# Window attention with its bias multiplied in on TensorE, maxima in two parts, and new orders of the work

**Trace summary.** The page is one execution under the profiler, slowest core; times in us unless marked ns, Lnnn a source line. Parts: engine busy times, 40 slices in busy tenths (PEclk is TensorE's granted clock), DMA queues, the critical chain, the costliest instruction groups (busy, mean ns, idle before and its releaser), DMA issues. The chain is left out here.

```text
span 219.1 us, 4653 instructions; the slowest of 8 cores (211.4 to 219.1 us)
## 1 busy us (share of the span) xinstructions
PE 176.0 (80%) x1854; PEld 123.9 (57%) x1854; DVE 125.4 (57%) x347; ACT 107.7 (49%) x182; POOL 34.9 (16%) x119
## 2 busy tenths in 40 slices
PE   8439875677856687697998998875978999999994
PEld 2216443566634364397895655431554677688783
DVE  3695899556664524642348876992761993234221
ACT  2334989254326151124424553358659665852720
POOL 3530000026021000342122000000010015311310
PEclk9955999855999959958999999998899999999999
DMA  6828200000000000000000000000000000000000
GB/s 140 262 83 209 93 1 3 0 3 3 3 3 1 1 0 0 0 3 0 3 0 0 3 0 0 3 0 0 3 1 3 1 0 3 0 11 10 2 19 18
DMA packets 3041, 4.87 MB, mean 22 GB/s; under 512 B 1214, under 2 KB 2252, under 8 KB 3020
## 3 DMA queue, kind: packets, MB, share of 16 engines
q1 hardware_dynamic: 2728, 4.18, 7.1%
q10 hardware_dynamic: 292, 0.39, 0.5%
HBM read 4.27 MB, written 0.31 MB: 21 GB/s over the span
## 5 line engine op out<-in xcount | busy, mean ns | idle before, releaser
L931 DVE TENSOR_REDUCE nmax_c<-ps 128x4 f32<-128x1024 f32 x18 | 21.6, 1221 | 10.9 <-PE ps L1341 10.7
L1341 PE MATMUL ps<-stacks_t 64*64 64x64 bf16 (+1 forms) x432 | 17.7, 233 | 10.9 <-ACT prob L1289 3.2
L1341 PEld LDWEIGHTS ps<-stacks_t 64*64 64x64 bf16 (+1 forms) x432 | 8.5, 113 | 23.3 <-issue 10.3
L1431 PE MATMUL ps<-identb,stacks 128*128 128x128 bf16 x216 | 18.0, 243 | 3.3 <-ACT stacks_t L1146 2.2
L1289 ACT ACTIVATE prob<-ps 128x1024 f32<-128x1024 f32 x18 | 17.7, 1029 | 4.9 <-PE ps L1341 4.9
L1431 PEld LDWEIGHTS ps<-identb,stacks 128*128 128x128 bf16 x216 | 15.4, 111 | 7.4 <-issue 4.3
L1341 PE MATMUL ps<-turned_x,we 128*128 128x256 f32 x72 | 19.0, 390 | 0.0
L1341 PE MATMUL ps<-we,hidden 128*128 128x96 f32 x144 | 18.0, 278 | 0.0
L1341 PEld LDWEIGHTS ps<-we,hidden 128*128 128x128 f32 x144 | 16.8, 192 | 1.1 <-issue 1.0
L1319 ACT ACTIVATE hidden<-ps 128x512 f32<-128x512 f32 x18 | 10.6, 598 | 11.0 <-PE ps L1341 11.0
L1341 PEld LDWEIGHTS ps<-conv,xpp 128*128 128x128 f32 x108 | 15.5, 234 | 0.5 <-POOL xpp L542 0.4
(11 more groups left out here) (246 smaller groups left out, 331.7 us busy)
## 6 DMA issues: line engine op xcount, KB each, us to landing
we<-in_we SPq DMA_DIRECT2D x1, 768.0 KB, 5.6
sample<-in_sample SPq DMA_DIRECT2D x1, 672.0 KB, 9.2
we<-in_we SPq DMA_DIRECT2D x1, 576.0 KB, 7.5
conv<-in_conv SPq DMA_DIRECT2D x1, 545.0 KB, 8.1
hidden<-in_ffn SPq DMA_DIRECT2D x1, 530.0 KB, 6.2
hy<-bt_scratch SPq DMA_DIRECT2D x8, 42.4 KB
x_all<-in_x SPq DMA_DIRECT2D x3, 96.0 KB, 3.1
out<-u_hid SPq DMA_DIRECT2D x3, 96.0 KB, 1.6
```

The source lines that it names most:

```text
L931: v.tensor_reduce(dst, src, AX.X, ALU.max, negate=True).then_inc(sem("c_mx"), 1)
L1341: return m.matmul(o, l, r, start=start, stop=stop)
L1431: ins = m.transpose(psb[:, t, cols(p)], two, identb[:])
```

**Timings so far.**

- median of 3 runs: 220.79 us (219.41 to 222.77)
- the profiled execution: 220.84 us, span 219.1 us on the slowest core; 211.4 to 216.4 us on the others
- TensorE busy: 176.0 us (80% of the span)
- VectorE busy: 125.4 us (57%)
- ScalarE busy: 107.7 us (49%)
- GpSimd busy: 34.9 us (16%)
- mean granted clock of TensorE, this core: 0.907
- the same, the other cores: 0.921 to 0.929

**Computes.**

```python
# block 1: window attention, 12 heads of 8 channels, windows of 64 tokens
qn = q / max(norm(q), 1e-12); kn = k / max(norm(k), 1e-12)
attn = (qn @ kn.T) * exp(min(logit_scale, log(100))) + bias      # bias = 16 * sigmoid(table)
attn = softmax(attn + mask); x = x + (attn @ v) @ proj_w.T + proj_b
# block 2: two layers with sign weights, a quantization by each group's largest value, and a gelu
# block 3: offsets by convolution, bilinear sampling, attention over all 256 tokens
attn = softmax((q @ k.T) * HC ** -0.5); x = x + (attn @ v) @ w_o + b_o
# block 4: 4 experts, 2 chosen per token
```

**Modification.** The bias is no longer exponentiated and multiplied into the probabilities; for each of four banks an identity matrix is multiplied with it on TensorE (float32, 384 columns) and the turned scores are added into the same bank. The negated maximum is stacked in two bf16 parts in place of three, in both attentions. The inverse norms take eight operations in place of ten, by other polynomials. The identity is sent in a transfer of its own ahead of the rest of its pack, and the table and its weights are sent from the other queue. All plans and the numbers of idle-time products are written anew. The core of the diff:

```diff
-WARM = {"a_tk.0": 2, "a_stt0.0": 3, "a_s0.1": 4, "a_pv0.0": 4, "a_ont.1": 3, "a_x2t.1": 2, "gam1.2": 1, "w2m.0": 5,
-        "gam2.2": 6, "yt.1": 6, "c_conv.0": 1, "c_s0.1": 4, "c_stt0.0": 2}
+WARM = {"a_xt.1": 7, "a_s1.1": 4, "a_x2t.1": 2, "a_x2t.2": 3, "gam1.2": 3, "w2m.0": 6, "gam2.2": 6, "yt.1": 13, "c_s0.1": 1,
+        "c_stt0.0": 3, "c_ont.0": 4, "c_stt3.1": 1}
...
+    ident=(("ident", P, (P,)),),
+    first=(("wqkv", P, (3 * C,)), ("lscale", P, (2, TILES, HEADS)), ("maskc", P, (2 * TILES, PADCOLS))),
...
-                for _ in range(3):
-                    own.link(v.tensor_tensor(nt[:], y, y, ALU.mult))
-                    own.link(v.scalar_tensor_tensor(nt[:], nt[:], -0.5, s, ALU.mult, ALU.mult))
-                    own.link(v.scalar_tensor_tensor(y, nt[:], 1.5, y, ALU.add, ALU.mult))
-                v.tensor_tensor(y, y, lscale[:].rearrange("p a t h -> p (a t h)"), ALU.mult).then_inc(sem("a_rn"), 1)
+                own.link(v.tensor_tensor(nt[:], y, y, ALU.mult))
+                own.link(v.tensor_tensor(nt[:], nt[:], s, ALU.mult))
+                own.link(v.scalar_tensor_tensor(nt[:], nt[:], -10.0 / 3, nt[:], ALU.add, ALU.mult))
+                own.link(v.scalar_tensor_tensor(y, nt[:], 5.0, y, ALU.add, ALU.mult))
+                own.link(v.tensor_tensor(nt[:], y, y, ALU.mult))
+                own.link(v.scalar_tensor_tensor(nt[:], nt[:], -0.5 * CUBIC * CUBIC, s, ALU.mult, ALU.mult))
+                own.link(v.scalar_tensor_tensor(y, nt[:], 1.5, y, ALU.add, ALU.mult))
+                v.scalar_tensor_tensor(y, y, CUBIC, lscale[:].rearrange("p a t h -> p (a t h)"), ALU.mult, ALU.mult).then_inc(sem("a_rn"), 1)
...
                 own.link(v.tensor_copy(stacks[:, i, 0, :, TOP], n))
-                own.link(v.tensor_tensor(r, n, stacks[:, i, 0, :, TOP], ALU.subtract))
-                own.link(v.tensor_copy(stacks[:, i, 0, :, TOP + 1], r))
-                return v.tensor_tensor(stacks[:, i, 0, :, TOP + 2], r, stacks[:, i, 0, :, TOP + 1], ALU.subtract)
+                return v.tensor_tensor(stacks[:, i, 0, :, TOP + 1], n, stacks[:, i, 0, :, TOP], ALU.subtract)
...
-            def a_pb(i, u):
-
-                if i == 0 and u == 0:
-                    dve.wait_ge(sem("tables"), 8)
-                dve.wait_ge(*at("a_exp", i, u + 1))
-                half = prob_a[:, i % 2, 2 * u:2 * u + 2]
-                v.tensor_tensor(half, half, biast[:, 2 * u:2 * u + 2].rearrange("p s t g n -> p s (t g n)"), ALU.mult).then_inc(sem("a_pb"), 1)
...
-            def bias_exp(i):
-
-                act.wait_ge(sem("weights"), 4 + 2 * GROUPS)
-                b = biast[:].rearrange("p s t g n -> p (s t g n)")
-                a.activation(b, b, ACT.Exp).then_inc(sem("tables"), 1)
...
             def a_stt(i, u):
 
                 banks.take([4 + 2 * u, 5 + 2 * u], "a_exp", i, u + 1)
-                warm(f"a_stt{u}.{i}", 4 + 2 * u)
+                if i == 0 and u == 0:
+                    pe.wait_ge(sem("weights"), 4 + 2 * GROUPS)
+                for s in range(2 * u, 2 * u + 2):
+                    mm(ps[:, 4 + s, 0:TILES * HG * WIN], ident[:], biast[:, s].rearrange("p t g n -> p (t g n)"), True, False)
                 if u == 0:
                     pe.wait_ge(*at("a_q2", i))
                 for g in range(HG):
                     for t in range(TILES):
-                        ins = window_scores(g, t, u, stacks_t[:, i, 1], stacks_t[:, i, 0])
+                        ins = window_scores(g, t, u, stacks_t[:, i, 1], stacks_t[:, i, 0], False)
                 ins.then_inc(sem("a_st"), 1)
...
-                    pe.wait_ge(*at("a_pb", i))
+                    pe.wait_ge(*at("a_exp", i))
```

More of the change, by code:

```diff
@@ L80 @@
 MAGIC = 1597463007.0
+CUBIC = 0.375
 STRIP_OF = (0, 1, 2, 3, 2, 3)
@@ L85 @@
 PLAN_PE = """
[L86 to L97, removed]
@@ L98 @@
-c_dn1.2 c_dn2.2 c_up4.2 c_up5.2 c_dn3.2 c_dn4.2 c_dn5.2
+a_xt.0 table_0.0 a_qkv.0 table_1.0 sums_1.0 a_xt.1 a_tk.0 sums_2.0 a_qkv.1 a_tq.0 table_2.0 a_s0.0 conv_weights.0 a_s1.0 a_xt.2
+a_qkv.2 a_nm.0 a_stt0.0 a_tk.1 a_stt1.0 a_tq.1 a_pv0.0 a_s0.1 a_s1.1 a_pv1.0 a_osel.0 a_nm.1 a_stt0.1 a_ont.0 a_tk.2 a_proj.0
+a_tq.2 a_stt1.1 a_s0.2 a_x2t.0 bias_turn.0 a_s1.2 a_y1.0 a_pv0.1 a_pv1.1 a_nm.2 a_osel.1 a_stt0.2 a_ont.1 a_stt1.2 a_proj.1
+a_pv0.2 a_pv1.2 a_osel.2 a_ont.2 a_x2t.1 a_proj.2 a_y1.1 a_x2t.2 a_y1.2 gam1.2 w2m.0 w2m.1 w2m.2 gam2.2 yt.0 yt.1 c_xt.0 c_q.0
@@ new lines @@
+yt.2 c_conv.0 c_xt.1 c_tq.0 c_xt.2 c_q.1 c_tt.0 c_offs.0 c_conv.1 c_conv.2 c_tt.1 c_sel0.0 c_offs.1 c_tt.2 c_sel1.0 c_sel2.0
+c_offs.2 c_sm.0 c_sel0.1 c_kv.0 c_sel1.1 c_sel2.1 c_tq.1 c_sel0.2 c_sm.1 c_sel1.2 c_tk.0 c_sel2.2 c_s0.0 c_s1.0 c_kv.1 c_q.2
+c_s2.0 c_s3.0 c_sm.2 c_s4.0 c_tk.1 c_s5.0 c_s0.1 c_s1.1 c_q2.0 c_stt0.0 c_stt1.0 c_stt2.0 c_tq.2 c_stt3.0 c_pv0.0 c_stt4.0
+c_stt5.0 c_pv1.0 c_s2.1 c_s3.1 c_pv2.0 c_s4.1 c_osel.0 c_s5.1 c_kv.2 c_ont.0 c_q2.1 c_proj.0 c_stt0.1 c_stt1.1 c_tk.2 c_stt2.1
@@ new lines @@
+c_stt3.1 c_x3t.0 c_pv0.1 c_stt4.1 c_up0.0 c_stt5.1 c_pv1.1 c_s0.2 c_s1.2 c_pv2.1 c_up1.0 c_gate.0 c_s2.2 c_s3.2 c_up2.0 c_osel.1
+c_up3.0 c_s4.2 c_ont.1 c_up4.0 c_proj.1 c_up5.0 c_s5.2 c_dn0.0 c_dn1.0 c_q2.2 c_x3t.1 c_dn2.0 c_stt0.2 c_stt1.2 c_gate.1 c_up0.1
+c_stt2.2 c_up1.1 c_stt3.2 c_pv0.2 c_stt4.2 c_stt5.2 c_dn3.0 c_pv1.2 c_pv2.2 c_dn4.0 c_osel.2 c_up2.1 c_dn5.0 c_ont.2 c_up3.1
+c_proj.2 c_up4.1 c_dn0.1 c_dn1.1 c_up5.1 c_x3t.2 c_dn2.1 c_gate.2 c_up0.2 c_dn3.1 c_dn4.1 c_dn5.1 c_up1.2 c_up2.2 c_dn0.2
@@ L99 @@
+c_up3.2 c_dn1.2 c_dn2.2 c_up4.2 c_up5.2 c_dn3.2 c_dn4.2 c_dn5.2
 """
 PLAN_ACT = """
[L102 to L109, removed]
@@ L110 @@
-c_h4.1 c_h5.1 c_x3c.2 c_h0.2 c_h1.2 c_ge.2 c_h2.2 c_h3.2 c_h4.2 c_h5.2
+a_xnt.0 lscale_exp.0 table_0.0 a_sq.0 table_1.0 a_hi.0 a_mid.0 a_xnt.1 a_kt.0 a_sq.1 a_qt.0 table_2.0 a_hi.1 a_xnt.2
+conv_weights.0 a_mid.1 signs_1.0 a_sq.2 a_exp0.0 a_kt.1 a_exp1.0 a_qt.1 a_hi.2 a_ot.0 a_mid.2 a_oc.0 a_kt.2 a_exp0.1 a_qt.2
+a_exp1.1 a_x2c.0 bias_put.0 a_y1c.0 a_ot.1 a_oc.1 a_exp0.2 a_exp1.2 a_ot.2 a_oc.2 a_x2c.1 a_y1c.1 a_x2c.2 a_y1c.2 signs_2.0
+gelu_table.0 gelus.2 b_y2.0 b_y2.1 b_y2.2 c_xnt.0 c_xp.0 c_qh.0 c_qm.0 c_xnt.1 c_xp.1 c_qt.0 c_tg.0 c_qh.1 c_th.0 c_xnt.2 c_xp.2
@@ new lines @@
+c_qm.1 c_tg.1 c_hy0.0 c_hy1.0 c_tg.2 c_th.1 c_th.2 c_xsc.0 c_hy0.1 c_hy1.1 c_kh.0 c_km.0 c_qt.1 c_hy0.2 c_hy1.2 c_xsc.1 c_kt.0
+c_kh.1 c_qh.2 c_km.1 c_xsc.2 c_kt.1 c_qm.2 c_exp0.0 c_exp1.0 c_exp2.0 c_exp3.0 c_exp4.0 c_exp5.0 c_qt.2 c_ot.0 c_kh.2 c_km.2
+c_oc.0 c_exp0.1 c_exp1.1 c_kt.2 c_x3c.0 c_exp2.1 c_exp3.1 c_exp4.1 c_exp5.1 c_h0.0 c_ot.1 c_h1.0 c_h2.0 c_h3.0 c_oc.1 c_h4.0
+c_h5.0 c_ge.0 c_x3c.1 c_exp0.2 c_exp1.2 c_exp2.2 c_ge.1 c_exp3.2 c_exp4.2 c_exp5.2 c_h0.1 c_ot.2 c_h1.1 c_oc.2 c_h2.1 c_h3.1
@@ L111 @@
+c_h4.1 c_x3c.2 c_h5.1 c_ge.2 c_h0.2 c_h1.2 c_h2.2 c_h3.2 c_h4.2 c_h5.2
 """
 PLAN_DVE = """
[L114 to L121, removed]
@@ L122 @@
-c_mx4.2 c_mx5.2 c_x3.1 c_nx.2 c_xn3.1 c_pr.0 c_q2c.2 c_gt.0 c_gs.1 c_ym0.0 c_pr.1 c_on.2 c_ym1.0 c_x3.2 c_gt.1 c_xn3.2 c_ym0.1
-c_gs.2 c_pr.2 c_ym1.1 c_gt.2 c_ym0.2 c_ym1.2
+a_st.0 a_st.1 a_xn.0 pads_a.0 lscale_min.0 weights_1.0 a_ss.0 a_nw.0 a_qn.0 weights_2.0 a_r1.0 a_xn.1 pads_a.1 a_lo.0
+weights_3.0 a_st.2 a_ss.1 a_xn.2 a_nw.1 a_qn.1 a_mx0.0 a_mx1.0 a_r1.1 a_nx.0 bias_8.0 a_q2.0 a_lo.1 a_ss.2 pads_a.2 a_nw.2
+a_qn.2 a_mx0.1 a_mx1.1 a_nx.1 a_r1.2 a_on.0 a_q2.1 a_lo.2 a_x1.0 a_x2n.0 a_mx0.2 a_mx1.2 a_nx.2 a_q2.2 a_on.1 a_x1.1 a_on.2
@@ new lines @@
+a_x2n.1 a_gm.0 a_x1.2 a_x2n.2 a_gm.1 a_gm.2 gx1.2 gr1.2 clip.0 qs1.2 clip.1 clip.2 gm2.0 gm2.1 gm2.2 gx2.2 gr2.2 clip2.0 qs2.2
+x2.0 c_st.0 clip2.1 c_xn.0 x2.1 clip2.2 c_st.1 c_qr.0 c_xn.1 x2.2 c_st.2 c_ql.0 c_cs.0 c_xn.2 c_cn.0 c_qr.1 c_ql.1 c_cs.1
+c_hat.0 c_cn.1 c_cs.2 c_cn.2 c_w0.0 c_w1.0 c_w2.0 c_hat.1 c_hat.2 c_w0.1 c_kr.0 c_w1.1 c_w2.1 c_kl.0 c_w0.2 c_w1.2 c_w2.2
+c_mx0.0 c_mx1.0 c_kr.1 c_mx2.0 c_mx3.0 c_kl.1 c_qr.2 c_mx4.0 c_mx5.0 c_nx.0 c_mx0.1 c_q2c.0 c_mx1.1 c_ql.2 c_mx2.1 c_mx3.1
+c_mx4.1 c_on.0 c_mx5.1 c_kr.2 c_nx.1 c_kl.2 c_q2c.1 c_x3.0 c_xn3.0 c_mx0.2 c_mx1.2 c_gs.0 c_mx2.2 c_on.1 c_mx3.2 c_mx4.2 c_x3.1
@@ L124 @@
+c_mx5.2 c_nx.2 c_xn3.1 c_pr.0 c_q2c.2 c_gt.0 c_gs.1 c_ym0.0 c_on.2 c_pr.1 c_ym1.0 c_x3.2 c_xn3.2 c_gt.1 c_ym0.1 c_gs.2 c_pr.2
+c_ym1.1 c_gt.2 c_ym0.2 c_ym1.2
 """
 PLAN_POOL = """
-a_ln.0 a_ln.1 pool_pads.0 a_ln.2 bias_cut.0 a_ln2.0 late.0 a_ln2.1 repad.0 a_ln2.2 c_ln.0 c_xz.0 c_sh.0 c_ln.1 c_ln.2 c_cr.0
-repad.1 repad.2 c_sh.1 c_sh.2 c_cr.1 c_cr.2 c_xz.1 c_xz.2 c_ln3.0 c_ln3.1 c_rank.0 c_rank.1 c_ln3.2 c_rank.2
+a_ln.0 a_ln.1 pool_pads.0 a_ln.2 bias_cut.0 a_ln2.0 repad.0 late.0 a_ln2.1 a_ln2.2 c_ln.0 c_xz.0 c_sh.0 repad.1 c_ln.1 c_xz.1
@@ L129 @@
+c_ln.2 c_cr.0 c_sh.1 c_sh.2 c_cr.1 repad.2 c_cr.2 c_xz.2 c_ln3.0 c_ln3.1 c_rank.0 c_rank.1 c_ln3.2 c_rank.2
 """
@@ L137 @@
 WARM_START = 12
-WARM = {"a_tk.0": 2, "a_stt0.0": 3, "a_s0.1": 4, "a_pv0.0": 4, "a_ont.1": 3, "a_x2t.1": 2, "gam1.2": 1, "w2m.0": 5,
-        "gam2.2": 6, "yt.1": 6, "c_conv.0": 1, "c_s0.1": 4, "c_stt0.0": 2}
```

(40 more changed lines are left out.)

**Outcome.** Change in run time: -4.8%.

The change made the kernel faster: the ratio to the kernel before is 0.9519 (95% interval 0.9426 to 0.9613), which on the median before of 220.35 us is 209.8 us. The plain median of its four executions, 214.36 us, holds two in which the cores of one die ran at a lower clock; the comparison leaves those out. The profiled execution took 208.68 us, with a span of 206.9 us on the slowest core and 205.0 us on the fastest. Before, the cores lay between 211.4 and 219.1 us. So the change saved 12.2 us on the slowest core, and it also drew the eight cores together.

The account below looks back on a forecast made before the run. No single engine was taken to bound the changed stretch, 25 to 66 us; hand-overs count. First attention 3 us, second 1, table and identity 1, clock 1 to 2: together 6 to 7 us, giving 214.3 us, range 209.8 to 219.3.

Parts of the forecast that it names:

- the clock was priced at 1 to 2 us: 75 to 85 us, clock at 0.66: more warming products ahead of that stretch may give back 1 to 2 us.
- The first attention: forecast 3 us: First attention: 8.3 us off VectorE, 1.5 off ScalarE, about half on the path, against some 2 us exposed: 3 us gained.
- The saving on VectorE: First attention: 8.3 us, from six bias products (5.6), small operations (about 0.45 an image) and shorter norms (0.4 an image).
- Half hidden: First attention, TensorE: twelve bias products cost about 9.4 us, perhaps half hidden behind VectorE's score copies and ScalarE's exponential.
- The forecast's way to a slower kernel: First attention: TensorE tight, bias products wholly exposed, clock falling; 9.4 us against 8 gained, near 223 us; slower: 0.06.
- The small chains: Maxima: two 0.2 us operations leave the second attention's path for two images, 1 us; first attention, about 0.45 us an image; norms 0.4.
- The front: forecast 1 us: Kernel start: the table computed ahead of the first projection and the identity arriving alone gain 1 us.

**Why the prediction was right in its direction and wrong in its size.**

The forecast was 214.3 us, some 6 us less than before, in a range of 209.8 to 219.3; the measured gain is 10.6 us by the ratio of 0.9519, and 209.75 us lies just below the range.

**The main cause.** Close to half of the gain, 6.1 of 12.2 us on the slowest core, is TensorE's clock in the binarized block and the first convolution. Before, the second layer's 18 records took up to 7.0 us and the convolution's 36 took 7.5; after, 4.2 each. More idle-time products in the waits for VectorE did it: with the new numbers of these products alone, the old kernel had 4.15 and 4.23 us on all eight cores and took 217.35 us on the mean in place of 221.2, and the new kernel with the old numbers had slowest cores of 212.7 us on the mean in place of 207.7. The other half, 4.5 us in the first attention and 1.6 us behind, came of the bias products, the short chains of small operations and the new orders of the engines' work together; how they share it is not shown. Of these the bias products cost most when they were taken back (7.8 us, some of it again the clock), but put alone into the old order they gained nothing.

**The step that failed: the clock was priced at 1 to 2 us, and it gave 6.1.** It was to come from more idle-time products, and that mechanism was right; the term was too small. It was read from one stretch of 10 us, 75 to 85, at 0.66, on one core. The second layer lies in it and gave 2.8 us. The next 15 us, with the convolution, stood at 0.78 and weren't counted; the convolution gave 3.3. Nor was it seen that the metric takes the slowest of eight cores: the second layer was slow on three cores and the convolution on seven, and the slowest core was one that lost both. The stretch from the first group maximum to the end of the first convolution became 3.8 us shorter on the mean of the cores, and 6.1 on the slowest. A granted clock between 0.50 and 1.00 is here a mean over TensorE's two levels, 1.2 and 2.4 GHz: the convolution's 36 records need 4.23 us at 1.00, and 7.51 on the slowest core before, where the clock is 0.50 from 94 to 99 us and 0.78 over the 15 us around. Within the 5.3 us from the last group maximum's product to the turn ahead of that convolution, TensorE had paused three times, for 1.23, 0.25 and 1.27 us by the timeline; after, with 13 products there, two pauses of 1.23 and 0.21 us are left. The Trainium skill says in "TensorE: Matmul & The Clock Gate", section "What's actually happening", that "the default state is throttled, and activity releases the throttle"; the trace agrees: with more products in the wait the convolution kept the upper level (4.23 us), with fewer it lost it (7.51).

**The first attention: forecast 3 us, measured 4.5, and the reasoning needs a correction.** The forecast took half of VectorE's and ScalarE's saving as lying on the path, and half of the bias products as hidden, whatever the order. (The saving on VectorE adds up to 8.15 us and not 8.3; that moves the term by 0.1.) With the bias back on VectorE and filler holding TensorE's stream, the new kernel's first attention took 47.9 us in place of 42.8, so the work on VectorE and ScalarE was on the path for 5.1 us, less what the clock took there (0.83 from 35 to 45 us, and below 1.00 on most cores from 55 to 75), and more than half of what they save. But the bias products alone made the old kernel 0.9% slower, though its clock rose to 1.00 in that stretch: image 1's turned keys stood behind both pairs, 3 us of TensorE, and moving them between the pairs brought 2.5 us of the first attention back. "Half hidden" was true only of an order that hides it. The forecast's way to a slower kernel, bias products wholly exposed, is what the old order showed in part, at 1.0086.

**The small chains: forecast 1 us in the second attention and 0.85 us of VectorE's time an image in the first; they were worth more, and not by themselves.** Undone in the new kernel they cost 4.4 us, of which 1.6 behind the first convolution, where the stretch to the end went from 116.6 back to 118.2 us. The forecast counted two images there. On the five cores whose clock stays at 1.00 there, the second image's maximum, counted from the end of the first convolution, came 0.5 us later, the third's 1.0 and the end 1.4, so the chains of all three images lay on the path; the rest of the 1.6 is the clock of the other three cores. Put alone into the old kernel the cuts gave 0.9949 with an interval that touches 1. Each operation pays for being one: a cast of 24 elements a partition took 0.22 us, a subtraction of 384 took 0.55. The Trainium skill, "VectorE: DVE Perf Modes", section "The TRN2 errata — SBUF-src ops pay a fixed extra latency per instruction", says that such operations pay a fixed time each, so that many small ones pay it many times. By that page's rule fewer operations help such chains more than fewer elements do; these two durations agree, sixteen times the elements for 2.5 times the time.

**The front: forecast 1 us, measured 0.0.** The first maxima stood at 26.05 us before and at 26.04 after on these cores, 26.2 and 25.9 on the mean of the eight. The new order lets VectorE wait for the second image's input ahead of the first image's normalization, and the first turn starts at 7.99 us in place of 6.50; the shorter norms made up for it. That this is where the identity's own transfer and the earlier table went is read from the timelines and was not tried by itself. The 1 us too much here and the 0.6 too little in the second attention nearly cancel in the sum, by chance.

**What does not add up, and why.** Taking single parts out of the new kernel cost 5.0 us (idle-time numbers), 7.8 us (bias) and 4.4 us (small chains) by the mean slowest core, 17 us for a gain of 10.6. On the mean over all cores it is 13.6 us for a gain of some 9.8 (216.2 to 206.4). Adding them to the old one gave 1.7 to 2.6%, -0.9% and 0.5%. Each part is worth what the others let it be worth: a chain cut short in one engine is seen only when the next engine in order is ready; that is a reading of these sums and was not tried by itself. How the rest of the first attention's gain divides among the places of the four orders stays open.

**What to carry to other kernels.**

Read TensorE's granted clock on every core and in every stretch before pricing a change, and multiply out what each stretch's products would take at 1.00: on a metric of the slowest core, a loss that hits three cores of eight is a loss of all. Idle-time products that filled an existing wait cost nothing here (5.28 us from product to turn with six of them and with thirteen) and can be tried alone in the old kernel. When work moves to another engine, look at which instruction stands behind it in that engine's order: the place of one piece in the list was worth 2.5 us here.

**What the runs showed of the hardware that was not expected.**

The granted clock differs between cores that run the same instructions on the same shapes: in one execution of the kernel before, the first convolution took 4.26 us on one core, 5.89 on another and 7.3 to 7.5 on six. In the new kernel with the old idle-time numbers, five cores kept 4.26 us. So a count of idle-time products that suffices on one core shows little; that all eight take the same time, as with the new numbers, shows more.

Two small operations of some 0.2 us less at each maximum moved the end of the stretch behind the first convolution by 1.6 us in the new orders and by 0.4 us in the old ones. That TensorE was busy for 49.86 of 50 us late in the old kernel did not tell which it would be.
